# Two stages beside a quantised feed-forward: dequantising in pieces inside the bridge ahead of it, rounding its product by token blocks inside the bridge behind it

## The chip, the cores and the metric

The kernel runs on one core of one Trainium2 chip. The metric is the device time of one execution in microseconds. Five engines take part, each with its own stream of instructions taken in order: TensorE (PE in the profile; PEld is its weight loads), VectorE (DVE), ScalarE (ACT), GpSimd (POOL) and SyncE (SP, which here only issues transfers). They meet through semaphores.

## What is computed

The reference is a decoder of two layers on 2048 tokens of 256 features, each layer an attention, a cross-attention and a feed-forward, each with a residual and a layer norm behind it. The change touches the feed-forward of the first layer, whose weights and activations are rounded to a grid and brought back:

```python
def act_qdq(x):
    scale = jnp.maximum(jnp.max(jnp.abs(x)) / qmax, 1e-12)
    return jnp.clip(jnp.round(x / scale), -qmax - 1.0, qmax) * scale

def lpbq_dequant(w):                       # blocks of 32 inputs share a scale
    wb = w.reshape(O, I // BLOCK, BLOCK)
    s = jnp.maximum(jnp.max(jnp.abs(wb), axis=-1, keepdims=True) / qmax, 1e-12)
    wq = jnp.clip(jnp.round(wb / s), -qmax - 1.0, qmax) * s
    return wq.reshape(O, I)

x = act_qdq(x)
up = act_qdq(x @ lpbq_dequant(w_up).T)
gate = act_qdq(x @ lpbq_dequant(w_gate).T)
gate = act_qdq(gate * fixed_qdq_u16(sigmoid(gate)))
o = act_qdq(gate * up)
return o @ lpbq_dequant(w_down).T
```

The two up-projections go from 256 to 768 features, the down-projection back to 256. Each `act_qdq` needs the largest value of its whole tensor before its first element can be rounded.

## The kernel before

The kernel is a row of stages. Each stage is an `nc.Block`: every engine has a written-out list of instructions, and at the end of a block all engines meet before the next one begins. Between the big stages of the decoder a helper also clears the semaphores that are no longer used (`Mem.reclaim`, L55; the `if done(...)` lines of the decoder).

**Bridges.** `bridge` (L82) stands between two stages. It works on four blocks of 512 tokens with these steps, named in a list `order` that every engine walks in the same order and from which each takes its own part:

- `close` g: TensorE multiplies the last stage's output by a weight (its output transposed first and copied to SBUF by ScalarE, when it lies token by token, L208 and L287; taken as it is when it lies feature by feature, as `hidden`), L222. VectorE adds it to the residual `x_tok` (L353) and takes the statistics of each of four tiles (L361, L363).
- `finish` g: VectorE adds epsilon to the variances (L368), ScalarE takes the root (L292), VectorE inverts it and makes the shift (L370, L372), and ScalarE normalises the four tiles (L296).
- `turn` g: TensorE transposes the normalised block (L233) and ScalarE copies it out feature by feature (L304).
- `work` and `v`: projections for the attention that follows, where a bridge has them.

Bridge `f0` (tiles `f_...`) stands ahead of the feed-forward and has no projections: close 0, close 1, finish 0, close 2, finish 1, turn 0, close 3, finish 2, turn 1, finish 3, turn 2, turn 3. Its SP list first issues the loads: the weight `wo`, the three raw feed-forward weights, and the weights of the attention after it (L436). Six PSUM banks hold products (`YB`), two hold transposes. Bridge `a1` (tiles `a_...`) stands behind the feed-forward: its `close` multiplies `hidden` = `gate`, six tiles of 128 features by 2048 tokens, by `wd`, and its order begins close 0, finish 0, close 1, turn 0.

**Dequantising.** `dequantise` (L1283) is a block of its own behind bridge `f0`, after a block that only waits for the three loads (`finish_load`, L1963). For each of the three weights VectorE runs seven steps, each waiting for the one before: the largest magnitude of each block of 32 (L1310), the scale (L1312), its inverse (L1314), the division (L1318), rounding by adding and subtracting a large constant (L1320), clipping (L1322), multiplying by the scale (L1324). Then TensorE transposes the result through two PSUM banks (L1335) and ScalarE copies each group out (L1343): 4 + 4 + 6 groups.

**The feed-forward.** `quantised_ffn` (L1347) begins with the largest value of `x_tok`. Its end is the last `act_qdq`, of the product in `gate`: VectorE makes the scale and its inverse (`scales(O, ...)`, L1458 to L1463), then for six tiles of 128 x 2048 ScalarE multiplies by the inverse and adds the large constant (L1404), and VectorE takes it away and multiplies by the scale (L1467). Then the block ends and bridge `a1` begins.

Of the kernel before, what the change touches and what calls it, by code (L numbers as in the profile page):

```python
# [15 lines left out]
P = 128  # L16
# [65 lines left out]
def bridge(nc, tag, x_tok, eye, fm, o_tok=None, hidden=None, w=None, resid=1.0, dst=None,  # L82
           affine=None, jobs=(), v_job=None, scan=None, looks=(), flag=None, arrive=None, ready=(), free_ready=(),
           quarter=None, aside=None, early=(), beside=(), ring=4, eps=LN_EPS):
# [8 lines left out]
    TPB, YB, PR, VB = (2, 2, 2, 2) if jobs else (2, 4, 0, 2) if v_job is not None else (2, 6, 0, 0)  # L93
# [34 lines left out]
    if free_work:  # L128

        order.append(("close", 0))  # L130
        for g in range(NB):
            if g + 1 < NB:
                order.append(("close", g + 1))
            order.append(("finish", g))
            interleave(quarter_of(free_work, g), quarter_of(free_v, g))
        for g in range(NB):
            order.append(("turn", g))
            follow(g, 0)
            order += [("scan", t) for t in looks[g::NB]]
            follow(g, 1)  # L140
    elif jobs:
        order += [("close", 0), ("finish", 0), ("close", 1)]
        for g in range(NB):
            order.append(("turn", g))
            follow(g, 0)
            if g + 1 < NB:
                order.append(("finish", g + 1))
            follow(g, 1)
            if g + 2 < NB:
                order.append(("close", g + 2))  # L150
    else:
        order.append(("close", 0))
        for g in range(NB + 1):
            if g + 1 < NB:
                order.append(("close", g + 1))
            if g < NB:
                order.append(("finish", g))
                interleave([], quarter_of(free_v, g))
            if g > 0:
                order.append(("turn", g - 1))  # L160
    for kind, g in order:
        if kind == "close" and o_tok is not None:
            for pair in range(TB // 2):
                tp_use[kind, g, pair] = len(tp_use)
        if kind == "turn":
            for f in range(FT):
                tp_use[kind, g, f] = len(tp_use)

    with ExitStack() as st:
# [4 lines left out]
        pv = [m.ps(f"pv{b}", [P, BANK]) for b in range(VB)]  # L174
# [18 lines left out]
        stored = [m.sem(f"stored{b}") for b in range(R)]  # L193
        scanned, own_in, spread, flagged = (m.sem(n) for n in ("scanned", "own_in", "spread", "flagged"))

        with nc.Block() as block:

            @block.tensor
            def _(pe):
                def close(g):  # L200
                    if o_tok is not None:
                        for pair in range(TB // 2):
# [7 lines left out]
                            last.then_inc(tp_done, 1)  # L210
                    for pair in range(TB // 2 if KF else 0):
# [52 lines left out]
                for kind, n in order:  # L264
# [4 lines left out]
                    elif kind in ("work", "v"):  # L269
# [4 lines left out]
                        if kind == "work":  # L274
                            project(n)
                        else:
                            v_tile(n)

            @block.scalar
            def _(act):  # L280
# [48 lines left out]

                for to, what, sem in beside:  # L330
                    act.dma_start(to, what).then_inc(sem, 16)
                for kind, n in order:
                    if kind == "close" and o_tok is not None:
# [3 lines left out]
                    elif kind == "turn":  # L337
                        keep_turned(n)
                    elif kind == "work":
                        split(n)  # L340
                        if n >= 1:
                            tail(n - 1)
                if work:
# [3 lines left out]
            def _(dve):  # L347
                def close(g):
                    for pair in range(TB // 2):
# [10 lines left out]
                        for t in (2 * y, 2 * y + 1):  # L360
                            dve.bn_stats(stats[:, t, :], x_tok[:, t, :]).then_inc(counted, 1)  # L361
                            dve.wait_ge(counted, t + 1)
                            dve.bn_aggr(mean_var[:, t, :], stats[:, t, :]).then_inc(measured, 1)  # L363

# [31 lines left out]
                for kind, n in order:  # L396
                    if kind == "close":
# [7 lines left out]
                    elif kind == "scan":  # L405
                        look_at(n)
                if scan is not None:
# [875 lines left out]
def dequantise(nc, tag, jobs, ident):  # L1283


    with ExitStack() as st:
        m = Mem(nc, st, tag)
        blocks = max(o // P * (i // BLK) for _, _, o, i in jobs)
        scale, inv = ([m.sb(f"{n}{b}", [P, blocks]) for b in range(2)] for n in ("scale", "inv"))
        q = [m.sb(f"q{b}", [P, blocks, BLK]) for b in range(2)]  # L1290
        ps = [m.ps(f"ps{b}", [P, BANK]) for b in range(2)]
        step = m.sem("step")
        turned = m.sem("turned")
        kept = m.sem("kept")
        groups = [(n, i, lo // P, hi // P) for n, (_, _, outs, ins) in enumerate(jobs)
                  for i in range(ins // P) for lo, hi in cols_of(outs)]
        through = [sum(g[0] <= n for g in groups) for n in range(len(jobs))]
        with nc.Block() as block:

            @block.vector  # L1300
            def _(dve):
                for n, (raw, _, outs, ins) in enumerate(jobs):
                    used = outs // P * (ins // BLK)
                    w = raw.rearrange("p o (b i) -> p (o b) i", i=BLK)
                    s, r, t = scale[n % 2][:, 0:used], inv[n % 2][:, 0:used], q[n % 2][:, 0:used, :]

                    def wide(c):
                        return c.unsqueeze(2).broadcast_to([P, used, BLK])

                    dve.tensor_reduce(s, w, op=ALU.max, axis=AX.X, apply_absolute_value=True).then_inc(step, 1)  # L1310
                    dve.wait_ge(step, 7 * n + 1)
                    dve.tensor_scalar(s, s, 1.0 / QW, 1e-12, ALU.mult, ALU.max).then_inc(step, 1)  # L1312
                    dve.wait_ge(step, 7 * n + 2)
                    dve.reciprocal(r, s).then_inc(step, 1)  # L1314
                    dve.wait_ge(step, 7 * n + 3)
                    if n >= 2:
                        dve.wait_ge(turned, through[n - 2])
                    dve.tensor_tensor(t, w, wide(r), ALU.mult).then_inc(step, 1)  # L1318
                    dve.wait_ge(step, 7 * n + 4)
                    dve.tensor_scalar(t, t, MAGIC, MAGIC, ALU.add, ALU.subtract).then_inc(step, 1)  # L1320
                    dve.wait_ge(step, 7 * n + 5)
                    dve.tensor_scalar(t, t, -QW - 1.0, QW, ALU.max, ALU.min).then_inc(step, 1)  # L1322
                    dve.wait_ge(step, 7 * n + 6)
                    dve.tensor_tensor(t, t, wide(s), ALU.mult).then_inc(step, 1)  # L1324

            @block.tensor
            def _(pe):
                for g, (n, i, o0, o1) in enumerate(groups):
                    pe.wait_ge(step, 7 * (n + 1))
                    if g >= 2:  # L1330
                        pe.wait_ge(kept, g - 1)
                    outs, ins = jobs[n][2:]
                    flat = q[n % 2][:, 0:outs // P * (ins // BLK), :].rearrange("p (o b) i -> p o (b i)", o=outs // P)
                    for o in range(o0, o1):
                        last = pe.transpose(ps[g % 2][:, (o - o0) * P:(o - o0 + 1) * P],  # L1335
                                            flat[:, o, i * P:(i + 1) * P], ident[:, :])
                    last.then_inc(turned, 1)

            @block.scalar
            def _(act):  # L1340
                for g, (n, i, o0, o1) in enumerate(groups):
                    act.wait_ge(turned, g + 1)
                    act.activation(jobs[n][1][:, i, o0 * P:o1 * P], ps[g % 2][:, 0:(o1 - o0) * P],  # L1343
                                   ACT.Copy).then_inc(kept, 1)


def quantised_ffn(nc, tag, x_tok, x_fm, wg, wu, gate, magic_cell):  # L1347
# [7 lines left out]
    with ExitStack() as st:  # L1355
# [6 lines left out]
        scale = m.sb("scale", [P, 5])  # L1362
        inv = m.sb("inv", [P, 5])
# [22 lines left out]
        with nc.Block() as block:  # L1386
# [15 lines left out]
            def _(act):  # L1402
# [40 lines left out]
                act.wait_ge(cells, 3 * (O + 1))  # L1443
                for f in range(F0T):
                    add_magic(O, f, gate[:, f, :], gate[:, f, :])

            @block.vector
            def _(dve):
# [62 lines left out]
                for f in range(F0T):  # L1511
                    take_magic(O, f, gate[:, f, :])
# [532 lines left out]
def decoder(nc, a, out, stop=99, dump=None):  # L2045
    Mem.retired.clear()
    with ExitStack() as top:
# [142 lines left out]
        with ExitStack() as st:  # L2190
            m = Mem(nc, st, "f0")
            wd = m.sb("wd", [P, F0T, D])
            gate = m.sb("gate", [P, F0T, T])
            w = [m.sb(f"w{n}", [P, FT, D]) for n in range(3)]
# [8 lines left out]
            with ExitStack() as inner:  # L2203
                p = Mem(nc, inner, "f0p")
                wg, wu = p.sb("wg", [P, FT, F0]), p.sb("wu", [P, FT, F0])
                with ExitStack() as raws:
# [3 lines left out]
                    wo_in, raw_in = r.sem("wo_in"), r.sem("raw_in")  # L2210
                    bridge(nc, "f0", x_tok, eye, fm_spare, o_tok=o_tok, w=wo,
                           ready=[(wo_in, 16)], early=[(wo[:, :, :], in_major(a["L0_xattn_wo"]), wo_in)]
                           + [(raw[n][:, :, :], a["L0_ffn_" + k].rearrange("(o p) i -> p o i", p=P), raw_in)
                              for n, k in enumerate(("w_gate", "w_up", "w_down"))] + a1_loads)
                    if done(1):
                        return
                    finish_load(nc, raw_in, 3)
                    dequantise(nc, "f0d", [(raw[0], wg, F0, D), (raw[1], wu, F0, D), (raw[2], wd, D, F0)], eye)
                quantised_ffn(nc, "f0q", x_tok, fm_spare, wg, wu, gate, magic_cell)
# [4 lines left out]
                   ready=[(a1_in, 16 * len(a1_loads))])  # L2224
# [122 lines left out]
```

## Time and profile before

| | us |
|---|---|
| median of 3 runs (lowest, highest) | 3077.82 (3074.09, 3077.89) |
| the profiled execution's own time | 3077.43 |
| its span, first to last instruction | 3075.6 |

Over the span TensorE is busy for 87%, VectorE for 72%, ScalarE for 62%, GpSimd for 8%, and the mean granted TensorE clock is 0.915 of full speed. These shares are averages over stages with different limits; the stages of this change lie between 1301 and 1588 us of the span and are read from their own rows. In a row of a timeline the first number is the start, the second the time from the first to the last of the instructions merged in it; "xN" is their count, and brackets give the idle time before them and what ended it.

### The profile page before, as it was taken

How to read it: one execution, taken by the hardware profiler on the slowest of the kernel's cores; microseconds unless marked ns; L12 is line 12 of the kernel's file. 1: busy time of each engine (PE TensorE's matmuls, PEld its weight loads, DVE VectorE, ACT ScalarE, POOL GpSimd, SP SyncE). 2: the span in 40 equal slices, each digit the busy share in tenths (PEclk: the TensorE clock that was granted, in tenths of full speed). 3: DMA queues.
4: the chain of work that ended last, by engine and by line, in shares of the span. 5: the costliest groups of instructions: out<-in, count | busy, mean ns of one | idle time of the engine just before them, and what ended most of it. 6: DMA issues, size and time to landing. Idle time of an engine off the chain costs nothing. (4 is left out here: it accounts for less than half of the span.)

```text
span 3075.6 us, 97025 instructions
## 1 busy us (share of the span) xinstructions
PE 2683.8 (87%) x39216; PEld 1523.0 (50%) x39216; DVE 2205.4 (72%) x4475; ACT 1920.2 (62%) x3633; POOL 236.8 (8%) x499
## 2 busy tenths in 40 slices
PE   6799999968999999848267999998679999999595
PEld 3377787642444444333154566665314444443584
DVE  3787878648999999353945888883679999994413
ACT  5266666652788887734743577776517888788222
POOL 2000000021000000000002100000130000000202
PEclk9699999986999999969678899999859999999698
DMA  3333333221111111100003322220131112110244
GB/s 110 99 98 84 99 94 90 79 74 47 39 50 47 39 39 39 30 27 0 0 16 98 103 65 63 62 53 6 48 97 48 39 42 53 39 39 11 89 141 126
DMA packets 120843, 186.60 MB, mean 61 GB/s; under 512 B 32613, under 2 KB 89990, under 8 KB 120474
## 3 DMA queue, kind: packets, MB, share of 16 engines
q1 hardware_dynamic: 114506, 161.63, 18.8%
q10 hardware_dynamic: 4432, 15.21, 1.5%
q8 instruction: 309, 5.06, 0.7%
q0 software_dynamic: 1536, 4.20, 0.5%
q14 instruction: 60, 0.49, 0.1%
HBM read 147.90 MB, written 32.24 MB: 59 GB/s over the span
## 5 line engine op out<-in xcount | busy, mean ns | idle before, releaser
L875 ACT ACTIVATE x1a_probs<-x1a_scores 128x512 f32<-128x512 f32 (+1 forms) x832 | 438.6, 599 | 155.9 <-PE x1a_scores L748 152.9
L875 ACT ACTIVATE x0a_probs<-x0a_scores 128x512 f32<-128x512 f32 (+1 forms) x832 | 438.4, 599 | 154.2 <-PE x0a_scores L748 151.3
L927 DVE TENSOR_REDUCE x1a_max_part<-x1a_ring 128x1 f32<-128x512 f32 x768 | 481.9, 684 | 40.3 <-PE x1a_ring L732 23.5
L927 DVE TENSOR_REDUCE x0a_max_part<-x0a_ring 128x1 f32<-128x512 f32 x768 | 481.6, 684 | 38.8 <-PE x0a_ring L732 21.8
L875 ACT ACTIVATE c_mask<-a0a_scores 128x512 f32<-128x512 f32 (+3 forms) x640 | 319.9, 534 | 186.1 <-PE a0a_scores L756 119.9
L875 ACT ACTIVATE a1a_probs<-a1a_scores 128x512 f32<-128x512 f32 (+3 forms) x640 | 308.5, 534 | 137.1 <-PE a1a_scores L761 81.0
L732 PE MATMUL x1a_ring<-x1a_k_max,x1a_q_max 97*32 97x512 bf16 (+1 forms) x4096 | 343.9, 351 | 28.4 <-DMA x1a_k_max<-x_key_row 27.8
L732 PE MATMUL x0a_ring<-x0a_k_max,x0a_q_max 96*32 96x512 bf16 (+1 forms) x4096 | 342.9, 350 | 17.9 <-DMA x0a_k_max<-kx_parts 17.3
L748 PE MATMUL a0a_scores<-a0a_q_exp,a0a_k_exp 99*32 99x512 bf16 (+3 forms) x2560 | 341.5, 351 | 5.7 <-DMA a0a_q_exp<-a0a_max_row 4.3
L732 PE MATMUL a0a_ring<-a0a_k_max,a0a_q_max 96*32 96x512 bf16 (+3 forms) x2560 | 325.2, 368 | 16.9 <-DMA a0a_band_m<-band_lines 14.4
L748 PE MATMUL x1a_scores<-x1a_q_exp,x1a_k_exp 100*32 100x512 bf16 (+1 forms) x3264 | 323.3, 383 | 9.1 <-DMA x1a_q_exp<-x1a_max_row 4.6
L748 PE MATMUL x0a_scores<-x0a_q_exp,x0a_k_exp 99*32 99x512 bf16 (+1 forms) x3264 | 322.1, 382 | 9.2 <-DMA x0a_q_exp<-x0a_max_row 4.6
L732 PE MATMUL a1a_ring<-a1a_k_max,a1a_q_max 96*32 96x512 bf16 (+3 forms) x2560 | 284.7, 368 | 16.6 <-DMA a1a_k_max<-k_parts 14.1
L748 PE MATMUL a1a_scores<-a1a_q_exp,a1a_k_exp 99*32 99x512 bf16 (+3 forms) x2560 | 287.4, 352 | 4.8 <-DMA a1a_q_exp<-a1a_max_row 4.2
L786 PE MATMUL a0a_o_ps<-c_mask,a0a_v_head 128*32 128x128 f32 (+3 forms) x1856 | 229.3, 419 | 0.4 <-ACT a0a_o_sb L862 0.2
L927 DVE TENSOR_REDUCE a0a_max_part<-a0a_ring 128x1 f32<-128x512 f32 (+3 forms) x384 | 211.1, 585 | 24.4 <-PE a0a_ring L732 24.4
L786 PE MATMUL x1a_o_ps<-x1a_probs,x1a_v_head 128*32 128x512 f32 (+1 forms) x1664 | 222.3, 592 | 0.9 <-ACT x1a_probs L875 0.7
L786 PE MATMUL x0a_o_ps<-x0a_probs,x0a_v_head 128*32 128x512 f32 (+1 forms) x1664 | 222.2, 592 | 0.9 <-ACT x0a_probs L875 0.7
L927 DVE TENSOR_REDUCE a1a_max_part<-a1a_ring 128x1 f32<-128x512 f32 (+3 forms) x384 | 209.9, 585 | 10.1 <-PE a1a_ring L732 9.4
L923 DVE CUSTOM_DVE_ANT_0 a0a_ring<-a0a_ring,a0a_band_m 128x512 f32<-128x512 f32 (+3 forms) x256 | 164.9, 649 | 67.1 <-PE a0a_ring L732 62.0
L756 PE MATMUL a0a_scores<-a0a_band_e,g_c 128*32 128x256 bf16 (+1 forms) x3648 | 205.3, 253 | 0.0
L786 PE MATMUL a1a_o_ps<-a1a_probs,a1a_v_head 128*32 128x128 f32 (+3 forms) x1856 | 202.0, 421 | 2.6 <-ACT a1a_probs L875 2.0
(363 smaller groups left out, 4054.4 us busy)
## 6 DMA issues: line engine op xcount, KB each, us to landing
e1w_w<-in_L_ffn_W_dram SPq DMA_DIRECT2D x16, 1024.0 KB, 7.9
c_mask<-in_mask_1x1xSxS_ff_dram ACTq DMA_DIRECT2D x12, 800.5 KB, 8.1
q_parts<-a_parts SPq DMA_DIRECT2D x48, 128.0 KB, 1.8
k_parts<-a_parts SPq DMA_DIRECT2D x48, 128.0 KB, 1.8
c_mask<-in_mask_1x1xSxS_ff_dram ACTq DMA_DIRECT2D x1, 3202.0 KB, 15.4
a0a_q_max<-q_parts SPq DMA_DIRECT2D x16, 192.0 KB, 2.9
a0a_q_max<-q_parts SPq DMA_DIRECT2D x48, 64.0 KB, 2.7
a0a_k_max<-k_parts SPq DMA_DIRECT2D x16, 192.0 KB, 3.1
```

The costliest lines, as they stand in the source:

```text
L732: last = pe.matmul(bank[j:j + 32, n * w:(n + 1) * w], q_max[b][0:rows_m, i * P + j:i * P + j + 32], k_max[b][0:rows_m, lo:hi], start=True, ...
L748: last = pe.matmul(bank[j:to, lo - base:hi - base], k_exp[b][0:rows_e, kt * P + j:kt * P + to], q_exp[b][0:rows_e, lo:hi], start=True, sto ...
L756: last = pe.matmul(bank[j:j + 32, x0 - base:x1 - base], flip[:, j:j + 32], band_e[b][:, t, x0 - kt * P:x1 - kt * P], start=False, stop=Tru ...
L786: mm = pe.matmul(o_ps[32 * j:32 * j + 32, c0 * P:BANK], v_head[b][0:rows, kt, :], src, start=kt == 0, stop=kt == last_kt, tile_position=(0 ...
L875: act.activation(probs[(b * NG + g) % 2][kt - kts[0]][0:rows, lo:hi], scores[score_bank(n, b)][0:rows, lo - base:hi - base], ACT.Exp).then ...
L923: dve.tensor_tensor_reduce(bank[:, 0:w], bank[:, 0:w], back_to_front(band, w), 1.0, -3.0e38, ALU.add, ALU.max, max_part[:, at, c:c + 1]).t ...
L927: dve.tensor_reduce(max_part[:, at, c:c + 1], bank[:, 0:w], op=ALU.max, axis=AX.X).then_inc(emptied, 1)
```

## The change

One: `dequantise` becomes `dequantiser`, which gives 35 pieces instead of a block: 21 VectorE steps (0.0 to 0.6 for the gate weight, 1.x for the up weight, 2.x for the down weight) and 14 turns (g0 to g13: TensorE transposes, ScalarE copies), each weight's turns put four steps behind its last step. Bridge `f0` takes them as `filler` and deals them out evenly behind its events from close 1 on. The blocks `finish_load` and `dequantise` go; each raw weight has its own load semaphore. The bridge's `YB` falls from 6 to 4, so that the filler has two PSUM banks.

By the rule `1 + n * 11 // 35` the pieces come to lie so: behind close 1: 0.0 to 0.3; finish 0: 0.4 to 0.6; close 2: 1.0 to 1.2; finish 1: g0, g1, g2; turn 0: g3, 1.3, 1.4; close 3: 1.5, 1.6, 2.0, 2.1; finish 2: 2.2, g4, g5; turn 1: g6, g7, 2.3; finish 3: 2.4, 2.5, 2.6; turn 2: g8, g9, g10; turn 3: g11, g12, g13.

Two: the last rounding leaves `quantised_ffn`, whose scales now live outside it, and goes into bridge `a1` as four steps `round`, each over one block of 512 tokens of all six tiles (128 x 3072 elements): `raise_` on ScalarE, `lower` on VectorE. Close g waits for rounding g. The order begins round 0, round 1, round 2, close 0, round 3, finish 0, close 1.

```diff
-    TPB, YB, PR, VB = (2, 2, 2, 2) if jobs else (2, 4, 0, 2) if v_job is not None else (2, 6, 0, 0)
+    TPB, YB, PR, VB = (2, 2, 2, 2) if jobs else (2, 4, 0, 2) if v_job is not None or filler is not None else (2, 6, 0, 0)
...
         order += [("close", 0), ("finish", 0), ("close", 1)]
+        if rounding is not None:
+            order = [("round", 0), ("round", 1), ("round", 2), ("close", 0), ("round", 3)] + order[1:]
...
+    if filler is not None:
+        spread_over = [[] for _ in order]
+        for n in range(filler["pieces"]):
+            spread_over[1 + n * (len(order) - 1) // filler["pieces"]].append(("fill", n))
+        order = [event for n, e in enumerate(order) for event in [e] + spread_over[n]]
...
+                    if rounding is not None:
+                        pe.wait_ge(rounded, g + 1)
                     for pair in range(TB // 2 if KF else 0):
...
+                def raise_(g):
+                    tokens = hidden[:, :, g * BANK:(g + 1) * BANK]
+                    act.activation(tokens, tokens, ACT.Identity, bias=rounding[2], scale=rounding[0]).then_inc(raised, 1)
...
+                def lower(g):
+                    tokens = hidden[:, :, g * BANK:(g + 1) * BANK]
+                    dve.wait_ge(raised, g + 1)
+                    dve.tensor_scalar(tokens, tokens, MAGIC, rounding[1], ALU.subtract, ALU.mult).then_inc(rounded, 1)
...
+    pieces = [("op", n, k) for n in range(len(jobs)) for k in range(STEPS)]
+    for n in range(len(jobs) - 1, -1, -1):
+        at = min(pieces.index(("op", n, STEPS - 1)) + 4, len(pieces))
+        pieces[at:at] = [("turn", g, None) for g, group in enumerate(groups) if group[0] == n]
...
+        if k == 0:
+            dve.wait_ge(arrived, 16)
+        else:
+            dve.wait_ge(step, STEPS * n + k)
...
+        pe.wait_ge(step, STEPS * (n + 1))
+        if g >= 2:
+            pe.wait_ge(kept, g - 1)
...
-                act.wait_ge(cells, 3 * (O + 1))
-                for f in range(F0T):
-                    add_magic(O, f, gate[:, f, :], gate[:, f, :])
...
-                for f in range(F0T):
-                    take_magic(O, f, gate[:, f, :])
...
-                    finish_load(nc, raw_in, 3)
-                    dequantise(nc, "f0d", [(raw[0], wg, F0, D), (raw[1], wu, F0, D), (raw[2], wd, D, F0)], eye)
```

The bodies of the seven steps, of the transposes and of the copies are those of before.

## Rows read from the trace of the kernel before

**Rows 1.** Three stages: us, then busy (count) of PE, PEld, DVE, ACT, POOL, PEclk, DMA, GB/s
```profile
1301.18:1350.71 49.53, 30.76 (x128) 25.27 (x128) 15.57 (x52) 18.79 (x37) 0.00 (x0) 0.74 0.23 72
1350.71:1380.67 29.96, 9.41 (x36) 6.44 (x36) 23.31 (x23) 5.79 (x14) 0.00 (x0) 0.56 0.00 1
1550.95:1564.65 13.70, 0.00 (x1) 0.03 (x1) 7.72 (x7) 12.06 (x7) 0.00 (x0) 0.50 0.00 0
```
**Rows 2.** Timeline of VectorE, dequantising the first weight, and the second's first step
```profile
1352.35 1.75 DVE L1310 TENSOR_REDUCE f0d_scale<-f0r_raw 128x48 f32<-128x1536 f32 x1 [6.95 <-PEq L1965]
...
1354.36 0.45 DVE L1314 RECIPROCAL f0d_inv<-f0d_scale 128x48 f32<-128x48 f32 x1
1354.85 1.76 DVE L1318 TENSOR_TENSOR f0d_q<-f0r_raw,f0d_inv 128x1536 f32<-128x1536 f32 x1
1356.64 0.96 DVE L1320 TENSOR_SCALAR f0d_q<-f0d_q 128x1536 f32<-128x1536 f32 x1
1357.63 0.96 DVE L1322 TENSOR_SCALAR f0d_q<-f0d_q 128x1536 f32<-128x1536 f32 x1
...
1360.31 1.75 DVE L1310 TENSOR_REDUCE f0d_scale<-f0r_raw 128x48 f32<-128x1536 f32 x1
```
**Rows 3.** Timeline of VectorE in bridge f0: finish 0, close 2, finish 1, finish 2
```profile
1317.98 0.14 DVE L368 TENSOR_SCALAR f_dev<-f_mean_var 128x4 f32<-128x4 f32 x1
...
1325.23 0.69 DVE L353 SCALAR_TENSOR_TENSOR g_x_tok<-g_x_tok,f_yp 128x512 f32<-128x512 f32 x1 [6.46 <-PE f_yp L222]
...
1329.39 0.14 DVE L368 TENSOR_SCALAR f_dev<-f_mean_var 128x4 f32<-128x4 f32 x1
...
1341.04 0.14 DVE L368 TENSOR_SCALAR f_dev<-f_mean_var 128x4 f32<-128x4 f32 x1
```
**Rows 4.** Timeline of ScalarE: copies in bridge f0, first and last copies of the dequantising
```profile
1320.78 1.05 ACT L287 ACTIVATE f_turned_o<-f_tp 128x512 f32<-128x512 f32 x2
...
1332.19 1.05 ACT L304 ACTIVATE g_o_tok<-f_tp 128x512 f32<-128x512 f32 x2
...
1361.60 0.87 ACT L1343 ACTIVATE f0p_wg<-f0d_ps 128x512 f32<-128x512 f32 x2 [10.89 <-PE f0d_ps L1335]
...
1379.52 0.81 ACT L1343 ACTIVATE f_wd<-f0d_ps 128x256 f32<-128x256 f32 x2 [0.42 <-PE f0d_ps L1335]
```
**Rows 5.** Timeline of TensorE: close 2, close 3, turn 3, turns of the weights
```profile
1321.41 6.14 PE L222 MATMUL f_yp<-f0r_wo,f_turned_o 128*128 128x256 f32 x16 [4.45 <-ACT f_turned_o L287]
...
1334.34 4.81 PE L222 MATMUL f_yp<-f0r_wo,f_turned_o 128*128 128x256 f32 x16
...
1348.13 1.94 PE L233 MATMUL f_tp<-g_c,g_x_tok 128*128 128x128 f32 x8 [1.63 <-ACT g_o_tok L304]
...
1360.44 1.54 PE L1335 MATMUL f0d_ps<-g_c,f0d_q 128*128 128x128 f32 x6 [10.37 <-DVE f0d_q L1324]
...
1376.34 3.57 PE L1335 MATMUL f0d_ps<-g_c,f0d_q 128*128 128x128 f32 x12 [4.54 <-DVE f0d_q L1324]
```
**Rows 6.** The last raw weight's transfer: its issue (timeline), and us to landing (issues)
```profile
1302.74 0.54 SPq L436 DMA_DIRECT2D f0r_raw<-in_L_ffn_w_down_dram  x1
...
f0r_raw<-in_L_ffn_w_down_dram SPq DMA_DIRECT2D x1, 768.0 KB, 8.4
```
**Rows 7.** Timelines: the last rounding, and the first close and finish of bridge a1
```profile
1550.99 12.02 ACT L1404 ACTIVATE f_gate<-f_gate,g_cells,f0q_inv 128x2048 f32<-128x2048 f32 x6 [6.50 <-DVE f0q_inv L1463]
...
1563.04 1.29 DVE L1467 TENSOR_SCALAR f_gate<-f_gate,f0q_scale 128x2048 f32<-128x2048 f32 x1 [0.70 <-ACT f_gate L1404]
1564.61 1.28 ACT L292 ACT_TABLE_LOAD   x1 [1.60 <-PEq L1386]
1564.65 22.95 PE L222 MATMUL a_yp<-f_wd,f_gate 128*128 128x256 f32 x96 [82.89 <-PEq L1386]
...
1572.10 0.69 DVE L353 SCALAR_TENSOR_TENSOR g_x_tok<-g_x_tok,a_yp 128x512 f32<-128x512 f32 x1 [7.77 <-PE a_yp L222]
...
1579.21 0.17 DVE L368 TENSOR_SCALAR a_dev<-a_mean_var 128x4 f32<-128x4 f32 x1
```

More of the change, by code:

```diff
@@ L83, in bridge @@
            affine=None, jobs=(), v_job=None, scan=None, looks=(), flag=None, arrive=None, ready=(), free_ready=(),
-           quarter=None, aside=None, early=(), beside=(), ring=4, eps=LN_EPS):
+           quarter=None, aside=None, early=(), beside=(), ring=4, eps=LN_EPS, filler=None, rounding=None):
     NB = T // BANK
@@ L173, in bridge @@
         ps = [m.ps(f"ps{b}", [P, BANK]) for b in range(PR)]
-        pv = [m.ps(f"pv{b}", [P, BANK]) for b in range(VB)]
+        pv = [m.ps(f"pv{b}", [P, BANK]) for b in range(VB if filler is None else 0)]
         turned_o = [m.sb(f"turned_o{b}", [P, FT, 2 * P]) for b in range(YB if o_tok is not None else 0)]
@@ L193, in bridge @@
         stored = [m.sem(f"stored{b}") for b in range(R)]
+        raised, rounded = m.sem("raised"), m.sem("rounded")
         scanned, own_in, spread, flagged = (m.sem(n) for n in ("scanned", "own_in", "spread", "flagged"))
@@ L277, in _ @@
                             v_tile(n)
+                    elif kind == "fill":
+                        filler["tensor"](pe, n)
             @block.scalar
@@ L332, in _ @@
                 for kind, n in order:
+                    if kind == "round":
+                        raise_(n)
                     if kind == "close" and o_tok is not None:
@@ L342, in _ @@
                             tail(n - 1)
+                    elif kind == "fill":
+                        filler["scalar"](act, n)
                 if work:
@@ L396, in _ @@
                 for kind, n in order:
-                    if kind == "close":
+                    if kind == "round":
+                        lower(n)
+                    elif kind == "close":
                         close(n)
@@ L406, in _ @@
                         look_at(n)
+                    elif kind == "fill":
+                        filler["vector"](dve, n)
                 if scan is not None:
@@ L1280 @@
 F0T = F0 // P
[L1283 to L1344, printed above, removed]
@@ L1347, in quantised_ffn, with dequantiser, vector, wide @@
-def quantised_ffn(nc, tag, x_tok, x_fm, wg, wu, gate, magic_cell):
+def dequantiser(m, jobs, ident):
+    STEPS = 7
+    blocks = max(o // P * (i // BLK) for _, _, o, i, _ in jobs)
+    scale, inv = ([m.sb(f"{n}{b}", [P, blocks]) for b in range(2)] for n in ("scale", "inv"))
+    q = [m.sb(f"q{b}", [P, blocks, BLK]) for b in range(2)]
+    ps = [m.ps(f"ps{b}", [P, BANK]) for b in range(2)]
+    step, turned, kept = m.sem("step"), m.sem("turned"), m.sem("kept")
+    groups = [(n, i, lo // P, hi // P) for n, (_, _, outs, ins, _) in enumerate(jobs)
+              for i in range(ins // P) for lo, hi in cols_of(outs)]
+    through = [sum(g[0] <= n for g in groups) for n in range(len(jobs))]
+    pieces = [("op", n, k) for n in range(len(jobs)) for k in range(STEPS)]
+    for n in range(len(jobs) - 1, -1, -1):
+        at = min(pieces.index(("op", n, STEPS - 1)) + 4, len(pieces))
+        pieces[at:at] = [("turn", g, None) for g, group in enumerate(groups) if group[0] == n]
+    def vector(dve, piece):
+        kind, n, k = pieces[piece]
+        if kind != "op":
+            return
+        raw, _, outs, ins, arrived = jobs[n]
+        used = outs // P * (ins // BLK)
+        w = raw.rearrange("p o (b i) -> p (o b) i", i=BLK)
+        s, r, t = scale[n % 2][:, 0:used], inv[n % 2][:, 0:used], q[n % 2][:, 0:used, :]
+        def wide(c):
+            return c.unsqueeze(2).broadcast_to([P, used, BLK])
+        if k == 0:
+            dve.wait_ge(arrived, 16)
+        else:
+            dve.wait_ge(step, STEPS * n + k)
+        if k == 0:
+            dve.tensor_reduce(s, w, op=ALU.max, axis=AX.X, apply_absolute_value=True).then_inc(step, 1)
+        elif k == 1:
+            dve.tensor_scalar(s, s, 1.0 / QW, 1e-12, ALU.mult, ALU.max).then_inc(step, 1)
+        elif k == 2:
+            dve.reciprocal(r, s).then_inc(step, 1)
+        elif k == 3:
+            if n >= 2:
+                dve.wait_ge(turned, through[n - 2])
+            dve.tensor_tensor(t, w, wide(r), ALU.mult).then_inc(step, 1)
+        elif k == 4:
+            dve.tensor_scalar(t, t, MAGIC, MAGIC, ALU.add, ALU.subtract).then_inc(step, 1)
+        elif k == 5:
+            dve.tensor_scalar(t, t, -QW - 1.0, QW, ALU.max, ALU.min).then_inc(step, 1)
+        else:
+            dve.tensor_tensor(t, t, wide(s), ALU.mult).then_inc(step, 1)
+    def tensor(pe, piece):
+        kind, g, _ = pieces[piece]
+        if kind != "turn":
+            return
+        n, i, o0, o1 = groups[g]
+        pe.wait_ge(step, STEPS * (n + 1))
+        if g >= 2:
+            pe.wait_ge(kept, g - 1)
+        outs, ins = jobs[n][2:4]
+        flat = q[n % 2][:, 0:outs // P * (ins // BLK), :].rearrange("p (o b) i -> p o (b i)", o=outs // P)
+        for o in range(o0, o1):
+            last = pe.transpose(ps[g % 2][:, (o - o0) * P:(o - o0 + 1) * P], flat[:, o, i * P:(i + 1) * P], ident[:, :])
+        last.then_inc(turned, 1)
+    def scalar(act, piece):
+        kind, g, _ = pieces[piece]
+        if kind != "turn":
+            return
+        n, i, o0, o1 = groups[g]
+        act.wait_ge(turned, g + 1)
+        act.activation(jobs[n][1][:, i, o0 * P:o1 * P], ps[g % 2][:, 0:(o1 - o0) * P], ACT.Copy).then_inc(kept, 1)
+    return {"pieces": len(pieces), "vector": vector, "tensor": tensor, "scalar": scalar}
@@ L1353, in quantised_ffn @@
+def quantised_ffn(nc, tag, x_tok, x_fm, wg, wu, gate, scale, inv, magic_cell):
     X, G, U, HID, O = range(5)
@@ L1361, in quantised_ffn @@
         wide = m.sb("wide", [P, 5])
-        scale = m.sb("scale", [P, 5])
-        inv = m.sb("inv", [P, 5])
         ps = [m.ps(f"ps{b}", [P, BANK]) for b in range(4)]
@@ L2193, in decoder @@
             gate = m.sb("gate", [P, F0T, T])
+            q_scale, q_inv = m.sb("q_scale", [P, 5]), m.sb("q_inv", [P, 5])
             w = [m.sb(f"w{n}", [P, FT, D]) for n in range(3)]
@@ L2209, in decoder @@
                     wo = r.sb("wo", [P, FT, D])
-                    wo_in, raw_in = r.sem("wo_in"), r.sem("raw_in")
+                    wo_in, raw_in = r.sem("wo_in"), [r.sem(f"raw_in{n}") for n in range(3)]
                     bridge(nc, "f0", x_tok, eye, fm_spare, o_tok=o_tok, w=wo,
                            ready=[(wo_in, 16)], early=[(wo[:, :, :], in_major(a["L0_xattn_wo"]), wo_in)]
-                           + [(raw[n][:, :, :], a["L0_ffn_" + k].rearrange("(o p) i -> p o i", p=P), raw_in)
-                              for n, k in enumerate(("w_gate", "w_up", "w_down"))] + a1_loads)
+                           + [(raw[n][:, :, :], a["L0_ffn_" + k].rearrange("(o p) i -> p o i", p=P), raw_in[n])
+                              for n, k in enumerate(("w_gate", "w_up", "w_down"))] + a1_loads,
+                           filler=dequantiser(Mem(nc, raws, "f0d"), [(raw[0], wg, F0, D, raw_in[0]),
+                                                                     (raw[1], wu, F0, D, raw_in[1]),
+                                                                     (raw[2], wd, D, F0, raw_in[2])], eye))
                     if done(1):
                         return
-                    finish_load(nc, raw_in, 3)
-                    dequantise(nc, "f0d", [(raw[0], wg, F0, D), (raw[1], wu, F0, D), (raw[2], wd, D, F0)], eye)
-                quantised_ffn(nc, "f0q", x_tok, fm_spare, wg, wu, gate, magic_cell)
+                quantised_ffn(nc, "f0q", x_tok, fm_spare, wg, wu, gate, q_scale, q_inv, magic_cell)
             bridge(nc, "a1", x_tok, eye, fm_spare, hidden=gate, w=wd,
@@ L2223, in decoder @@
                    v_job=(w[2], None, T, vb, v_sb), quarter=bqk[:, 0, :],
-                   ready=[(a1_in, 16 * len(a1_loads))])
+                   ready=[(a1_in, 16 * len(a1_loads))],
+                   rounding=(q_inv[:, 4:5], q_scale[:, 4:5], magic_cell[:, 0:1]))
         if done(2):
```

## The prediction

> **What bounds the kernel here.** The whole span says little: TensorE's 87% is an average over stages, and the chain that ended last reaches back only to the end of the program. I therefore read the busy time by stage first, and then the timelines of the stages that change. In bridge f0 no engine is full: in 49.5 us TensorE is busy for 30.8, ScalarE for 18.8 and VectorE for 15.6 [rows 1]. It is bound by hand-overs. The reader should see one of them: close 2's copies start at 1320.78, 2.8 us after finish 0 began at 1317.98, since ScalarE takes them only behind finish 0's root and normalisation, and close 2's matmuls start behind these copies [rows 3 to 5]. The dequantising is the opposite, a single engine's work: VectorE is busy for 23.3 of 30.0 us [rows 1], and each weight costs it 7.96 us (1352.35 to 1360.31 [rows 2]). In the last rounding ScalarE is the bound: six passes in 12.02 us, VectorE's last pass behind them, and TensorE idle until 1564.65 [rows 7]. All these stages end at barriers, so what is won in one moves all that follows by as much.
>
> **Part one: 35 pieces in bridge f0.** Removed is 29.96 us between the two stages, from 1350.71 to 1380.67 [rows 1]. In it are the barrier with the clearing of semaphores and the block `finish_load`, 1350.71 to 1352.35 = 1.64 us, and at the end a plain barrier from 1380.33, where the last copy ends [rows 4], to 1380.67 = 0.34 us. Taking one plain barrier off the first leaves an end of 1.30 us ahead of the feed-forward (bounds 0.34 and 1.64).
>
> What it adds is found by walking the new order, as a piece on VectorE or ScalarE stands in front of the bridge's next step, whether that is urgent or not.
>
> - The loads: the last weight is issued at 1302.74 and lands 8.4 us later [rows 6], 1311.1, ahead of the first piece at 1318. So the three new waits for arrival cost nothing; if they were late, all of VectorE's close 2 would stand behind them. SP issues the same transfers in the same order; POOL has nothing in this bridge.
> - Pieces 0.0 to 0.3 stand before finish 0: 1352.35 to 1356.64 [rows 2], +4.29. Finish 0, ScalarE's normalisation and so close 2's copies and matmuls are all 4.29 later. Pieces 0.4 to 0.6 (3.67) run while VectorE waits for close 2's first product (in the trace it begins 7.2 us after finish 0 [rows 3]): nothing. If close 2 came earlier they would cost up to 3.67.
> - Pieces 1.0 to 1.2 stand between close 2 and finish 1: 2.50 (1352.35 to 1354.85). Turn 0's copies, at 1332.19 before [rows 4], would now start at 1332.19 + 6.79 = 1338.98.
> - In front of them stand now g0, g1 and g2. TensorE had g0 and g1 ready long ago, but g2 needs g0's bank, whose copy waits behind finish 1. So: g0's copy and its signal, 0.9; g2's four transposes 1.0 and turn 0's first four 1.0 (eight take 1.94 at the low clock [rows 5]); the hand-over 0.25. Turn 0's first copy: 1342.1, +3.1. Bounds: 1.3 (three copies alone, at 0.87 a pair [rows 4]) and 4.
> - Close 3 ends 8.85 us after that copy (1332.19 to 1341.04). Now g3 is between, and the copies come at the pace of slower transposes: +0.7. Its matmuls: close 2 needs 7.98 us from first matmul to finish, close 3 only 6.70 [rows 3, 5], with a higher granted clock in the trace. Ahead of close 3 TensorE will now stand idle for some 6 us, so I take close 2's value: +1.28. Pieces 1.3 and 1.4 hide in VectorE's wait. Finish 2 could begin at 1342.1 + 10.8 = 1352.9.
> - Pieces 1.5, 1.6, 2.0, 2.1 stand before it: 2.68 + 2.01 = 4.69. Finish 2: 1357.6, against 1341.04.
> - From there ScalarE is the line: 2.8 us to the end of the normalisation, g4 and g5 0.87, turn 1 1.05, g6 and g7 0.9 = 1363.2; then finish 3's root. 2.2 and 2.3 hide under that. VectorE's shift is done at 1364.1, and only then come 2.4 to 2.6, 3.67: 1367.8.
> - The down weight's turns take 3.99 us (1376.34 to the end of the last copy, 1380.33 [rows 4, 5]). Turn 3 now lies in their middle with its eight transposes and a hand-over: 2.2. The bridge ends at 1374.0. (`YB` = 4 adds a wait of closes 2 and 3 for the sums of closes 0 and 1, which VectorE did before any piece: nothing.)
>
> Dequantised weights at 1374.0 instead of 1380.33, 1.30 instead of 0.34 behind it: the feed-forward begins at 1375.3 instead of 1380.67, **5.4 us** earlier. Bounds: turns without extra waits (-1.8), close 3 at the high clock (-1.3) and the short barrier (-1.0) give 9.5; four more groups handed over singly (+4) and the long barrier (+0.3) give 1.1.
>
> The Trainium skill (TensorE: Matmul & The Clock Gate, section on the clock gate) says that the array is at half rate by default and that activity releases it. Here close 3's matmuls show both paces, and by that rule the slow one is right; with the fast one the sum would be 1.3 us better.
>
> **Part two: the last rounding by token blocks.** Before, the first matmul of bridge a1 starts at 1564.65, 13.7 us behind the inverse of the scale [rows 1, 7]. Now a plain barrier comes first, 0.3 (1563.04 + 1.29 = 1564.33 to 1564.61; upper bound 1.64): ScalarE starts at 1551.27. One `raise` has 3072 elements in place of 2048: 12.02 / 6 x 1.5 = 3.0. One `lower`: 1.29 x 1.5 = 1.94. No row shows VectorE on six separate runs of 512; the upper bound is two of its slowest passes, which handle 1536 elements in 1.76 [rows 2] = 3.5, and I take 1.94, since it is the same instruction with the same operands. TensorE starts at 1551.27 + 3.0 + 1.94 + 0.2 = 1556.4, **8.2 us** earlier.
>
> Does it stay ahead? Round 1's `lower` ends at 1559.3, while close 0 is still running. Round 2's `lower` ends at 1562.3, before close 0's first product at 1556.4 + 7.45 = 1563.9 [rows 7]. Round 3's `lower` stands before finish 0: 14.56 us from first matmul to finish [rows 7] give 1571.0, now 1572.9; but turn 0 on TensorE waits for closes 0 and 1, which end at 1556.4 + 22.95 = 1579.4, and the normalisation is done by 1576. So this 1.9 is hidden by close 1; without that cover it would be paid. The table load (1.28 [rows 7]) falls behind the fourth raise (1563.3), in ScalarE's wait. POOL and SP are passed by nothing. Bounds: 5.4 (slow `lower`, long barrier) and 8.5.
>
> **The sum.** 5.4 + 8.2 = 13.6; 3077.43 - 13.6 = 3063.8 us. The profiled execution stands 0.4 us below the median of the three runs, 3077.82. By the bounds the gain lies between 6.5 and 18, or 3059 to 3071. A measurement of this kernel can tell about 0.2% (6 us) from no change.
>
> **Rivals.**
>
> - *All of the first part hidden.* VectorE is idle for 34 of bridge f0's 49.5 us, and the pieces need 23.3 [rows 1]. If they fell into idle time alone, the gain would be 28.7 + 8.2 = 37: 3040.5. Against it: the idle time is a wait inside a chain, and three of VectorE's seven groups of pieces stand ahead of a finish step. The Trainium skill (Perfetto Trace Analysis, Optimization Strategy) says that regimes with different contended engines may gain by being interleaved; by that the time would be this one. 5%.
> - *The first part wins nothing,* because closes 2 and 3 and the turns all run at the low clock and each turn's hand-over is paid: gain of the second part alone, 3069.2. 13%.
> - *The second part wins little,* for example because VectorE's `lower` on separate runs is slow and the barrier with its first instructions long: 5.4 + 3 = 8: 3069 to 3072. 6%.
> - *Slower.* The place is ScalarE's list in bridge f0: if every turn's hand-over stood in line between bridge steps (14 times some 1.6 us, 1.16 from the first transpose to the copy's start plus 0.45 for the copy [rows 4, 5], 22.5) and VectorE's 23.5 as well, the bridge would grow by 46 against the 28.7 removed: 17 lost, 8 won, 3086. It decides from the point where more than 36.9 us stand in line; my walk has 23.3. For it: g2 and g4 to g7 do stand in line. Against it: VectorE's pieces 0.4 to 0.6, 1.3 and 1.4, 2.2 and 2.3, 8.7 us, lie in waits longer than they are, and several turns come while ScalarE is waiting anyway. 4%.
>
> **Chances.** The forecast has 72%. The range 3058 to 3071.5 takes in the forecast's bounds, the case in which part one wins nothing and part of the little second part; outside are the fully hidden case, the slower one and what I may have missed, some 15%. Faster by over 0.2% (below 3071.3): the forecast, nearly all of the cases with one part, and the hidden case, 0.85; within 0.2%: 0.11; slower: 0.04.
>
> **What would show it.** In the changed kernel's trace: finish 0 of bridge f0 some 4.3 us later against the bridge's first transposes, finish 1 some 6.8, finish 2 some 16.6; the copies of g0 right behind finish 1's normalisation; the feed-forward's first VectorE instruction some 74 us behind the bridge's first load, instead of 79.5; two barriers fewer. A `raise` of 3.0 and a `lower` of 1.94 us, and the first matmul of a1 5.5 us behind the scale's inverse. The prediction is wrong if finish steps are not late (then it is the hidden case), if ScalarE waits for turns between bridge steps (then the slower one), or if a later stage takes a different time.

## The result, and the profile after

The changed kernel takes 3059.48 us (median of 6 runs, 3054.91 to 3063.71) against 3075.53 (6 runs, 3069.83 to 3077.89). The ratio is 0.9951, interval 0.994 to 0.9962: 12 to 18 us faster. Forecast were 3063.8 us and a gain of 13.6.

Two stages tell more than the total. The total of either kernel differs by 8 to 9 us between its executions. Stage A, profiled once in each kernel, took 79.49 us in both kernels without part one and 68.98 to 69.40 us in the three that share its code with the changed kernel. Stage A runs from the issue of bridge f0's first load to the feed-forward's first VectorE instruction; stage B from the end of the last scale's inverse to the first transpose of turn 0 in bridge a1.

| us | before | after | won | forecast |
|---|---|---|---|---|
| stage A | 79.49 | 68.98 | 10.5 | 5.4 |
| between A and B | 170.28 | 170.42 | -0.1 | 0 |
| stage B | 36.49 | 28.91 | 7.6 | 8.2 |

The two spans differ by 19.8 us: 18.0 lie here, 2.5 ahead of bridge f0 in code that did not change, and 0.6 is given back behind stage B.

Three windows of the changed kernel: stage A, close 3's sixteen matmuls, and stage B (columns as in [rows 1]).

```profile
1298.70:1367.68 68.98, 38.20 (x164) 32.34 (x164) 38.30 (x73) 24.38 (x51) 0.00 (x0) 0.72 0.15 52
...
1341.33:1345.05 3.72, 3.72 (x16) 2.96 (x16) 1.61 (x4) 0.59 (x1) 0.00 (x0) 1.00 0.00 0
...
1538.10:1567.01 28.91, 23.66 (x97) 20.33 (x98) 12.97 (x23) 15.02 (x10) 0.97 (x1) 0.81 0.00 1
```

VectorE's 38.3 us in stage A are nearly the sum of the 15.6 and 23.3 of [rows 1], 38.9, now beside the work of the other engines. Where it makes the chain late is seen in its timeline, that of [rows 3] with the pieces between (line 395 is now finish's first instruction, 375 the sum in close):

```profile
1315.55 1.72 DVE L1349 TENSOR_REDUCE f0d_scale<-f0r_raw 128x48 f32<-128x1536 f32 x1
...
1318.02 1.76 DVE L1357 TENSOR_TENSOR f0d_q<-f0r_raw,f0d_inv 128x1536 f32<-128x1536 f32 x1
1319.69 0.16 DVE L395 TENSOR_SCALAR f_dev<-f_mean_var 128x4 f32<-128x4 f32 x1
...
1333.08 0.11 DVE L395 TENSOR_SCALAR f_dev<-f_mean_var 128x4 f32<-128x4 f32 x1
...
1335.54 0.96 DVE L1359 TENSOR_SCALAR f0d_q<-f0d_q 128x1536 f32<-128x1536 f32 x1
1343.36 0.69 DVE L375 SCALAR_TENSOR_TENSOR g_x_tok<-g_x_tok,f_yp 128x512 f32<-128x512 f32 x1 [6.87 <-PE f_yp L234]
...
1351.47 0.16 DVE L395 TENSOR_SCALAR f_dev<-f_mean_var 128x4 f32<-128x4 f32 x1
```

Finish 0 would have begun at 1315.55 and begins at 1319.69, behind four pieces. Behind finish 1 there are still 6.87 us in which VectorE waits for TensorE. ScalarE in the same stretch, to be held against [rows 4]:

```profile
1333.87 2.08 ACT L310 ACTIVATE g_x_tok<-g_x_tok,f_shift,f_rstd 128x256 f32<-128x256 f32 x4 [0.44 <-DVE f_shift L399]
1335.85 0.84 ACT L1385 ACTIVATE f0p_wg<-f0d_ps 128x512 f32<-128x512 f32 x2
1337.69 0.60 ACT L1385 ACTIVATE f0p_wg<-f0d_ps 128x512 f32<-128x512 f32 x1 [1.00 <-PE f0d_ps L1376]
1338.55 0.60 ACT L318 ACTIVATE g_o_tok<-f_tp 128x512 f32<-128x512 f32 x1 [0.26 <-PE f_tp L245]
```

The copies of g0 and g1 come straight behind the normalisation, g2's a microsecond later behind its own transposes, and only then turn 0's first copy. Last, the start of bridge a1, to be held against [rows 7]:

```profile
1538.41 11.46 ACT L346 ACTIVATE f_gate<-f_gate,g_cells,f_q_inv 128x3072 f32<-128x3072 f32 x4 [6.76 <-PEq L1427]
1541.39 1.82 DVE L390 TENSOR_SCALAR f_gate<-f_gate,f_q_scale 128x3072 f32<-128x3072 f32 x1 [3.28 <-ACT f_gate L346]
1543.35 23.82 PE L234 MATMUL a_yp<-f_wd,f_gate 128*128 128x256 f32 x96 [74.44 <-DVE f_gate L390]
...
1551.67 0.69 DVE L375 SCALAR_TENSOR_TENSOR g_x_tok<-g_x_tok,a_yp 128x512 f32<-128x512 f32 x1 [2.78 <-PE a_yp L234]
```

TensorE starts 5.25 us behind the inverse instead of 13.70. But its first pair of tiles takes 8.32 us instead of 7.45.

### The profile page after: what moved, and what is told of

It is laid out like the page before. It is cut to its first block and busy times, and to the rows that moved or that the text cites. A ratio compares the mean times of both kernels' runs of the same rounds, so it can differ in the third digit from the quotient of the medians.

```text
span 3055.8 us, 97006 instructions
## 1 busy us (share of the span) xinstructions
PE 2679.7 (88%) x39216; PEld 1521.0 (50%) x39216; DVE 2205.8 (72%) x4473; ACT 1920.3 (63%) x3631; POOL 238.4 (8%) x499
## 5 line engine op out<-in xcount | busy, mean ns | idle before, releaser
L817 PE MATMUL a0a_o_ps<-c_mask,a0a_v_head 128*32 128x256 f32 (+3 forms) x1856 | 228.0, 419 | 0.4 <-ACT a0a_o_sb L893 0.2
```

The source lines that it names most:

```text
L817: mm = pe.matmul(o_ps[32 * j:32 * j + 32, c0 * P:BANK], v_head[b][0:rows, kt, :], src, start=kt == 0, stop=kt == last_kt, tile_position=(0 ...
```

## The experiments

Theory one: a piece costs its length where it stands ahead of a step that another engine waits for, and nothing in a wait that is longer than the piece. Theory two: the bridge grows by what VectorE's larger total needs, wherever the pieces stand. The edits are against the changed kernel. All times of the table are us from the issue of bridge f0's first load; "inverse to matmul" and "matmul to turn 0" make up stage B. The runs two ahead, two behind, turns behind close 3 and round 3 behind were executed once each, so only their stages are read and not their totals.

| run | finish 0 | finish 1 | turn 0's first copy | finish 2 | stage A | inverse to matmul | matmul to turn 0 |
|---|---|---|---|---|---|---|---|
| before | 16.80 | 28.21 | 31.01 | 39.86 | 79.49 | 13.70 | 22.79 |
| after | 20.99 | 34.38 | 39.85 | 52.77 | 68.98 | 5.25 | 23.66 |
| pieces only | 21.30 | 34.93 | 40.40 | 53.31 | 69.40 | 13.70 | 22.93 |
| rounding only | 16.94 | 28.41 | 31.21 | 40.06 | 79.49 | 5.25 | 23.67 |
| behind finish | 16.88 | 28.28 | 31.07 | 39.93 | 57.92 | 5.25 | 22.20 |
| two ahead | 20.99 | 37.84 | 43.30 | 56.22 | 72.41 | 5.25 | 23.70 |
| two behind | 19.85 | 32.74 | 38.20 | 51.03 | 67.15 | 5.25 | 23.47 |
| turns behind close 3 | 21.30 | 34.85 | 37.62 | 51.55 | 68.00 | 5.25 | 23.16 |
| round 3 behind | 21.18 | 34.71 | 40.17 | 53.09 | 69.18 | 5.25 | 23.73 |
| both placed anew | 16.76 | 28.10 | 30.90 | 39.75 | 57.74 | 3.17 | 23.17 |

**Pieces only.** The loop over `add_magic(O, ...)`, the loop over `take_magic(O, ...)` and bridge a1's call without `rounding` come back.

> Part one alone: the pieces stay in bridge f0, the last rounding goes back into the feed-forward. Stage A (bridge f0's first load issued to the feed-forward's first VectorE instruction; 79.5 us before, 69.0 after) should be 69.0, stage B (end of the last scale's inverse to the first transpose of turn 0 in bridge a1; 36.5 before, 28.9 after) 36.5. My theory, that the two parts do not touch each other and every barrier passes a gain on in full: about 10.5 us faster than before. Rival, that an earlier stage start only moves a later stage into another phase: stage lengths between the two differ by more than 1 us, and the gain is not the sum.

Ratio 0.997, interval 0.996 to 0.9981: 6 to 12 us faster. Stage A is 69.40, stage B 36.63.

**Rounding only.** `finish_load` and `dequantise` come back.

> Part two alone: the block that dequantises is back, the rounding by token blocks stays in bridge a1. Stage A 79.5, stage B 28.9 (within 1 us, as TensorE's clock rises at a different moment of close 0): about 7.6 us faster than before. Rival: the earlier start of TensorE in bridge a1 is paid back in the attention behind it, and the gain is near 0.

Ratio 0.998, interval 0.9969 to 0.9991: 3 to 10 us faster. Stage A is 79.49, stage B 28.92. So the parts do not touch each other: their stages keep their lengths (the stretch between A and B is 170.66 and 170.39 us), and the gains by the ratios, 9 and 6 us, add up to the 15 of both within their intervals (0.0030 + 0.0020 against 0.0049 of 3075). Neither rival holds.

**Behind finish.** The even deal is replaced by a place for each piece:

```diff
-        for n in range(filler["pieces"]):
-            spread_over[1 + n * (len(order) - 1) // filler["pieces"]].append(("fill", n))
+        for n, at in enumerate(filler["slots"]):
+            spread_over[at].append(("fill", n))
```

Behind finish 0 come 0.0 to 0.5, behind turn 0 0.6 and 1.0 to 1.4, behind close 3 g0 to g3, behind finish 2 1.5 and 1.6, behind finish 3 2.0 to 2.6, behind turn 2 g4 to g7, behind turn 3 g8 to g13.

> The changed kernel with the same 35 pieces dealt out by hand: no VectorE piece stands ahead of finish 0, 1 or 2's urgent steps, the first two weights' pieces lie behind finish 0 and turn 0, g0 to g3 behind close 3 and the third weight behind finish 3. Theory one (a piece costs its length where it stands ahead of a step that is late next, and nothing in a wait that is longer): finish 0 begins as in the kernel before, finish 3 as in the kernel before within 2 us, stage A 57 to 60, some 10 us faster than the changed kernel. Theory two (VectorE's work has grown by 23.5 us and the bridge by what does not fit, wherever it stands): stage A stays near 69.

Ratio to the kernel before 0.9907, interval 0.9891 to 0.9924; 3045.61 us. Finish 0, finish 1, turn 0 and finish 2 stand within 0.1 us of the kernel before, and stage A is 57.92. VectorE does the same work as in the changed kernel, and stage A is 11 us shorter. In its timeline the six pieces fill the wait for close 2's product, of which 0.31 of 6.46 us are left:

```profile
1315.92 0.16 DVE L399 SCALAR_TENSOR_TENSOR f_shift<-f_mean_var,f_rstd 128x4 f32<-128x4 f32 x1
1316.01 1.75 DVE L1352 TENSOR_REDUCE f0d_scale<-f0r_raw 128x48 f32<-128x1536 f32 x1
...
1321.28 0.96 DVE L1364 TENSOR_SCALAR f0d_q<-f0d_q 128x1536 f32<-128x1536 f32 x1
1322.55 0.69 DVE L375 SCALAR_TENSOR_TENSOR g_x_tok<-g_x_tok,f_yp 128x512 f32<-128x512 f32 x1 [0.31 <-PE f_yp L234]
```

Theory two falls. One step of the expectation missed: VectorE's first step of finish 3 begins at 43.86 instead of 40.56, 3.3 us later and not within 2, behind 1.5 and 1.6; ScalarE's root behind it is only 0.6 us late, as ScalarE is busy until then in both kernels. The bridge still ends 7.3 us later than in the kernel before: the third weight's seven steps begin behind finish 3, at 44.8, and end at 52.8, and its last copy ends at 56.8.

**Two ahead, two behind.** Two extra reductions, ahead of piece 1.0 or behind piece 1.4:

```diff
+        if kind == "dummy":
+            if n:
+                dve.wait_ge(extra, n)
+            dve.tensor_reduce(spare[:, :], jobs[0][0].rearrange("p o (b i) -> p (o b) i", i=BLK), op=ALU.max, axis=AX.X,
+                              apply_absolute_value=True).then_inc(extra, 1)
+            return
```

> The changed kernel with two more reductions of 128 x 1536 (1.75 us each, results not used) on VectorE between close 2 and piece 1.0, so ahead of finish 1. Theory one: turn 0's first copy, finish 2 and stage A all 3.5 us later, stage A 72.5. Theory two would give the same here; what tells is the run with the same two reductions behind finish 1.

> The changed kernel with the same two extra reductions of 128 x 1536 (1.75 us each, results not used) on VectorE behind piece 1.4, in the wait of 6.9 us for close 3's first product. Theory one: stage A as in the changed kernel, 69.0 within 0.5. Theory two (VectorE's total counts): 72.5.

Ahead, finish 1 and all behind it are 3.4 to 3.5 us later, and stage A is 72.41. Behind, the wait for close 3's product takes them up:

```profile
1333.51 0.96 DVE L1370 TENSOR_SCALAR f0d_q<-f0d_q 128x1536 f32<-128x1536 f32 x1
1334.38 3.53 DVE L1342 TENSOR_REDUCE f0d_spare<-f0r_raw 128x48 f32<-128x1536 f32 x2
1341.23 0.69 DVE L375 SCALAR_TENSOR_TENSOR g_x_tok<-g_x_tok,f_yp 128x512 f32<-128x512 f32 x1 [3.31 <-PE f_yp L234]
```

The wait falls from 6.87 to 3.31 us, and finish 2 follows finish 1 by 18.29 us (18.39 in the changed kernel, 18.38 with the two ahead). Stage A came out at 67.15, shorter than forecast: 1.1 of the 1.8 were won ahead of the first piece, where close 1's matmuls began at 10.09 instead of 11.23, and most of the rest in close 2's matmuls (5.19 us instead of 5.75). Same work, same engine, 3.4 us or nothing by place.

**Turns behind close 3.** g0 to g3 move from finish 1 and turn 0 to close 3.

> The changed kernel with g0 to g3 moved behind close 3, out of the way of turn 0's copies; VectorE's pieces where they were. My pricing: turn 0's first copy directly behind finish 1's normalisation, 2.6 us earlier, and close 3 without g3. If close 3's matmuls stay at the high clock, finish 2 begins 2.6 to 3 earlier and stage A is 66 to 67. Rival: the transposes of g0 to g3 and turn 0 kept TensorE busy ahead of close 3 and so brought the high clock; without g0 to g3 close 3's sixteen matmuls take 4.8 to 6.1 us instead of 3.7, finish 2 begins only 0.5 to 1.5 earlier, stage A 67.5 to 68.5.

Turn 0's first copy comes 2.77 us behind finish 1 instead of 5.47, and close 3's first matmul 5.20 instead of 8.25. But the sixteen matmuls take 5.08 us instead of 3.72. In TensorE's timeline they stand behind 6.72 us of idle time and close 3's own transposes:

```profile
1339.13 1.97 PE L218 MATMUL f_tp<-g_c,g_o_tok 128*128 128x128 f32 x8 [6.72 <-ACT g_o_tok L318]
1340.93 5.08 PE L234 MATMUL f_yp<-f0r_wo,f_turned_o 128*128 128x256 f32 x16
```

And the window of these matmuls gives a mean granted clock of 0.72, where the changed kernel has 1.00:

```profile
1340.93:1346.01 5.08, 5.08 (x19) 4.22 (x19) 1.61 (x4) 0.60 (x1) 0.00 (x0) 0.72 0.00 0
```

The changed kernel's TensorE, in the same place, was idle for as long, 7.03 us, but then had 4.7 us of work ahead of the matmuls: g2, turn 0, g3 and the same transposes.

```profile
1336.57 1.09 PE L1376 MATMUL f0d_ps<-g_c,f0d_q 128*128 128x128 f32 x4 [7.03 <-DVE f0d_q L1359]
...
1339.58 1.70 PE L218 MATMUL f_tp<-g_c,g_o_tok 128*128 128x128 f32 x8
1341.33 3.72 PE L234 MATMUL f_yp<-f0r_wo,f_turned_o 128*128 128x256 f32 x16
```

Of the 3.05 us won at the first matmul 1.7 are left at finish 2 (16.70 behind finish 1 instead of 18.39), and stage A is 68.00. The rival of the expectation holds: the turns in front of close 3 delayed turn 0's copy by 2.7 us, and with them in front the matmuls ran at the high clock. All ten traces agree: close 3's matmuls took 3.72 us in each of the five kernels that have g2, turn 0 and g3 directly in front, and 4.74 to 5.08 us in the five that have only close 3's own transposes there. In windows of 1 us the mean granted clock of the changed kernel is 0.50 from 1337 to 1340 and 1.00 from 1341, ahead of the first matmul at 1341.33; in this run it is 0.50 until 1343 and 1.00 only from 1344, three microseconds behind the first matmul at 1340.93.

**Round 3 behind finish 0.**

```diff
-            order = [("round", 0), ("round", 1), ("round", 2), ("close", 0), ("round", 3)] + order[1:]
+            order = [("round", 0), ("round", 1), ("round", 2)] + order[:2] + [("round", 3)] + order[2:]
```

> The changed kernel with the fourth rounding moved from ahead of finish 0 to behind it in bridge a1. Theory: its 1.8 us ahead of finish 0 are covered by close 1's matmuls on TensorE; finish 0 begins 1.8 us earlier and stage B stays 28.9 within the clock's 0.9. Rival: finish 0 is on the path, stage B 27.1.

Finish 0 begins 15.50 us behind the first matmul instead of 17.01, 1.5 us earlier and not 1.8, and turn 0 after 23.73 instead of 23.66. The fourth rounding ahead of finish 0 was covered by close 1's matmuls, as forecast.

**Both placed anew.** The list of "behind finish", and in bridge a1 five roundings instead of four:

```diff
+    cuts = [0, BANK // 2] + [g * BANK for g in range(1, NB + 1)]
...
-            order = [("round", 0), ("round", 1), ("round", 2), ("close", 0), ("round", 3)] + order[1:]
+            order = [("round", n) for n in range(4)] + [("close", 0), ("round", 4)] + order[1:]
...
-                    if rounding is not None:
-                        pe.wait_ge(rounded, g + 1)
                     for pair in range(TB // 2 if KF else 0):
                         y = TB // 2 * g + pair
+                        if rounding is not None:
+                            pe.wait_ge(rounded, y + 1 if g == 0 else g + 2)
...
-                    tokens = hidden[:, :, g * BANK:(g + 1) * BANK]
+                    tokens = hidden[:, :, cuts[g]:cuts[g + 1]]
```

> The pieces dealt out as in the run behind finish, and the first rounding of bridge a1 cut in halves of 256 tokens, one for each pair of close 0. Stage A as in that run. TensorE's first matmul in a1 stands behind one raise of 1536 elements (1.57) and one lower (0.96) instead of 2.98 and 1.82: 2.3 us earlier, stage B 26.6 within the clock's 0.9. If the theory holds, some 12 us faster than the changed kernel and 27 faster than the kernel before; if the halves cost what they save (one more hand-over, ScalarE's raises later), stage B stays 28.9.

3043.21 us; ratio to the kernel before 0.9887, interval 0.9871 to 0.9904. This is the fastest of all, 16 us below the changed kernel by the medians and 30 to 40 below the kernel before by the interval, where some 12 and 27 were forecast; its two stages are 31.9 us shorter than before. TensorE starts 3.17 us behind the inverse instead of 5.25, 2.1 us earlier (2.3 forecast), and stage B is 26.34. Against "behind finish" alone the gain cannot be told in the total: the intervals overlap, and that run's stage B was 27.45 by a faster first pair.

## Why the prediction was right, and where it was off

The direction and the mechanism held: both parts won, and the bridge grew by what stands ahead of its urgent steps. The time, 3059.5, lies in the range, but part one won nearly twice its 5.4 us: its 10.5 lie outside its own bounds of 1.1 to 9.5. The two stages' 18.0 us just reach the summed bounds, 18, because part two stayed 0.9 below its upper bound while part one passed its own by 1.0; that much was luck. By steps, in us later than in the kernel before:

| | forecast | measured |
|---|---|---|
| finish 0 | 4.3 | 4.2 |
| finish 1 | 6.8 | 6.2 |
| turn 0's first copy | 9.9 | 8.8 |
| finish 2 | 16.6 | 12.9 |
| end of the bridge | 23.3 | 18.4 |
| barrier behind it, its length | 1.30 | 1.08 |

- *The pieces ahead of finish steps* were sized rightly, and the runs with two more reductions show the rule itself.
- *Close 3 at the low clock* is the step that failed. From turn 0's first copy to finish 2 the walk is 2.6 us too long, half of the 5.1 by which part one was undersized, and 2.4 of it are these matmuls. I took close 2's 6.14 us [rows 5], because TensorE would stand idle ahead of it; it took 3.72 at a granted clock of 1.00. What I had overlooked is that g2, turn 0, g3 and close 3's own transposes, which I had priced only as a delay, are TensorE's work straight ahead of these matmuls. Over the 8.3 us before them the mean granted clock was still 0.59. With g0 to g3 away the matmuls took 5.08 at 0.72. The Trainium skill's rule (TensorE: Matmul & The Clock Gate, section on the clock gate), that activity releases the clock, agrees with these two runs; my use of it counted only the idle time. The bound for the high clock was too small as well, 1.3 us: it took close 3's 4.81 us in the kernel before for the fast pace, but the mean granted clock there was 0.77:

```profile
1334.34:1339.15 4.81, 4.81 (x19) 4.04 (x19) 1.61 (x4) 0.60 (x1) 0.00 (x0) 0.77 0.00 0
```

- *Smaller terms.* Up to turn 0's first copy the walk is 1.1 too long: close 2's matmuls took 5.75 us instead of 6.14, and the hand-over of g2 was 0.4 us shorter than priced. From finish 2 to the end of the bridge it is 1.2 too long, 0.8 of it behind the last piece (5.43 against 6.2). The barrier was 0.2 shorter.
- *Part two* was right at the start (8.45 earlier, 8.2 forecast: a `lower` took 1.82, a `raise` 2.94 in the mean) and lost 0.9 in the first pair of tiles, for which the sum had no term. The fourth rounding was hidden.
- *Rivals.* That one of the parts wins little falls, with 10.5 and 7.6 us. The slow kernel's mechanism is real, as turns do stand in ScalarE's way, but small: 2.7 us at turn 0's first copy. How far the pieces hide is no property of the work: with another deal of the same pieces stage A is 57.9, where the bridge of [rows 1] and the measured barrier alone would be 49.5 + 1.1 = 50.6. The Trainium skill says (Perfetto Trace Analysis, Optimization Strategy) that interleaving regimes with different contended engines may improve performance; both kernels agree, with 10.5 and 21.6 us less in stage A.

## What to carry to other kernels

Work dealt into a chain of hand-overs is paid where it stands ahead of a step that another engine waits for, and free in a wait that is longer than it. An even deal by count meets these places only by luck; put the pieces behind the step that releases the other engine, and size each group by the idle time that the trace shows there. Count on TensorE what a moved turn does to the clock of the matmuls behind it, not only its own time.

## What the runs showed of the hardware

The first pair of tiles of bridge a1, the same matmuls behind a long idle time of TensorE, took 6.86 to 8.39 us over the ten profiles. In two of them the mean granted clock stands beside it: 0.73 in the 7.45 us of the kernel before, 0.65 in the 8.32 us of the changed kernel. The changed kernel's windows of this pair and of what follows show the clock at full speed only in the second. The pair moves stage B by up to 1.5 us, as much as some of the edits. Why it differs from run to run stays open.

```profile
1543.35:1551.67 8.32, 8.32 (x25) 6.86 (x26) 3.64 (x3) 7.80 (x4) 0.97 (x1) 0.65 0.01 2
...
1551.67:1567.00 15.33, 15.33 (x72) 13.44 (x71) 7.50 (x19) 2.28 (x5) 0.00 (x0) 1.00 0.00 0
```

And bridge f0 began anywhere from 1296.3 to 1304.9 us of the span, behind code that is the same in all ten kernels. So parts of a few us are better read from the lengths of their stages than from totals.
